# Per-block thresholds in the plan that orders TensorE's work in a pairwise-interaction tower

## The diff under test

Three places of the plan read their numbers from a table with one row for each block, where they had constants: the bar for sums (2.2, less 0.5 for each product pending over five), the bar for output pieces (2.2, less 0.7 for each piece they are behind their even pace) and the bar for turns (1.8). A sixth number shifts which of sums and outputs goes first when both are due. The forced cases (seven pending, pieces over 2 behind) stay, as do all other rules.

```diff
+PACE = [
+    (2.0, 0.4, 1.8, 1.0, 1.8, -0.6),
+    (2.6, 0.6, 2.2, 0.7, 1.6, -0.6),
+    (2.2, 0.2, 2.2, 0.8, 1.8, -0.4),
+    (2.6, 0.7, 2.8, 0.5, 2.0, -0.4),
+    (2.2, 0.2, 2.8, 0.5, 2.2, -0.6),
+]
...
+        sums_at, sums_by, top_at, top_by, turn_at, first = PACE[t]
...
-                if pending >= PSLOTS and can_near or late >= 0 and behind > 2.2 - 0.5 * late and late >= slow:
+                if pending >= PSLOTS and can_near or late >= 0 and behind > sums_at - sums_by * late and late >= slow + first:
...
-                elif slow > 0 and behind > 2.2 - 0.7 * slow or slow > 2:
+                elif slow > 0 and behind > top_at - top_by * slow or slow > 2:
                     make(where)
-                elif may_turn() and side <= pe and behind > 1.8:
+                elif may_turn() and side <= pe and behind > turn_at:
                     turn(where)
```

## The computation

```python
e = jnp.stack([tbl_0[ids[:, 0]], ..., tbl_31[ids[:, 31]]], axis=1)   # (2048, 32, 64)
idx_i, idx_j = np.triu_indices(32, k=1)                               # 496 pairs
left = jnp.einsum('bpd,pde->bpe', e[:, idx_i, :], L0_rec_W)           # L0_rec_W (496, 64, 64)
z = jnp.sum(left * e[:, idx_j, :], axis=-1)                           # (2048, 496)
h = jnp.concatenate([z, dense_ctx], axis=1)                           # (2048, 512)
h = jnp.maximum(h @ W_top1 + b_top1, 0.0)                             # 512
h = jnp.maximum(h @ W_top2 + b_top2, 0.0)                             # 256
y = h @ W_top3                                                        # (2048, 1)
```

## Baseline

| | before |
|---|---|
| time, median of 3 runs | 800.62 us (800.62 to 801.89) |
| the profiled execution: its time, its span | 801.06 us, 799.3 us |
| TensorE matmuls busy | 760.0 us (95%), 4468 instructions |
| VectorE busy | 651.5 us (82%), 769 instructions |
| ScalarE busy | 605.3 us (76%), 4620 instructions |
| GpSimd busy | 573.1 us (72%), 628 instructions |
| TensorE busy in the first 20, the next 50 us | 5.74, 41.99 us |

### One profiled run, no edit

One profiled execution on the slowest core, in us unless ns is written; L12 is line 12 of the kernel. 1 busy time (PEld: TensorE's weight loads), 2 busy tenths in 40 slices (PEclk: granted clock), 3 DMA queues, 4 the chain that ended last, 5 costly groups with the idle time before them and its releaser, 6 DMA issues. The chain is left out here.

```text
span 799.3 us, 16168 instructions
## 1 busy us (share of the span) xinstructions
PE 760.0 (95%) x4468; PEld 324.2 (41%) x4468; DVE 651.5 (82%) x769; ACT 605.3 (76%) x4620; POOL 573.1 (72%) x628
## 2 busy tenths in 40 slices
PE   2788899999999999999999999999999999999998
PEld 1455444444433333333334444443434433334333
DVE  1477788989986788899898888888887999999960
ACT  1456387898867786888899888889885787978942
POOL 6777777777777777777777777777777728778830
PEclk9999999999999999999999999999999999999999
DMA  4771221111122121111222121111123100100010
GB/s 133 210 255 28 54 47 28 47 28 28 48 54 54 28 53 28 28 28 28 56 54 54 27 55 27 27 28 27 27 55 80 28 11 1 27 2 1 2 29 1
DMA packets 27435, 36.45 MB, mean 46 GB/s; under 512 B 10608, under 2 KB 13856, under 8 KB 27344
## 3 DMA queue, kind: packets, MB, share of 16 engines
q0 software_dynamic: 16384, 16.81, 10.0%
q1 hardware_dynamic: 10672, 18.50, 7.9%
q10 hardware_dynamic: 288, 0.10, 0.0%
HBM read 26.97 MB, written 0.01 MB: 34 GB/s over the span
## 5 line engine op out<-in xcount | busy, mean ns | idle before, releaser
L911 ACT ACTIVATE cprods<-cprods 128x64 f32<-128x64 f32 x2236 | 535.3, 244 | 12.5 <-DVE cprods L1008 12.1
L911 ACT ACTIVATION_READ_ACCUMULATOR cprods<-cprods 128x1 f32 x2236 | 424.4, 190 | 0.0
L646 POOL DMA_INDIRECT raw<-in_tbl,idx x352 | 332.9, 946 | 108.3 <-issue 105.5
L999 DVE TENSOR_TENSOR prods<-left,x 128x1024 f32<-128x1024 f32 (+2 forms) x328 | 313.7, 983 | 62.9 <-PE left L732 50.6
L731 PE MATMUL left<-x,w 64*128 64x512 f32 (+2 forms) x656 | 274.7, 524 | 7.7 <-DVE cprods L1008 6.4
L1008 DVE TENSOR_TENSOR cprods<-left,kept 128x1024 f32<-128x1024 f32 x192 | 233.6, 1220 | 50.8 <-PE left L746 45.5
L732 PE MATMUL left<-x,w 64*128 64x512 f32 (+2 forms) x656 | 275.0, 524 | 0.0
L745 PE MATMUL left<-w,x 64*128 64x512 f32 x384 | 205.1, 619 | 2.7 <-DVE cprods L1008 1.4
L746 PE MATMUL left<-w,x 64*128 64x512 f32 x384 | 205.4, 620 | 0.0
L646 POOL DMA_INDIRECT kept<-in_tbl,idx x160 | 151.5, 947 | 51.8 <-issue 48.5
L731 PEld LDWEIGHTS left<-x,w 64*128 64x128 f32 x656 | 110.1, 191 | 139.3 <-issue 77.9
(11 more groups left out here) (47 smaller groups left out, 398.9 us busy)
## 6 DMA issues: line engine op xcount, KB each, us to landing
mixed<-x SPq DMA_DIRECT2D x48, 128.0 KB
raw<-in_tbl,idx POOLq DMA_INDIRECT x352
w<-in_w_pairs SPq DMA_DIRECT2D x5, 768.0 KB, 5.6
kept<-in_tbl,idx POOLq DMA_INDIRECT x160, 2.4
mixed<-x SPq DMA_DIRECT2D x16, 96.0 KB
w<-in_w_pairs SPq DMA_DIRECT2D x2, 640.0 KB, 4.0
w<-in_w_top SPq DMA_DIRECT2D x1, 1024.0 KB
w<-in_w_pairs SPq DMA_DIRECT2D x2, 448.0 KB, 3.2
```

What stands on the lines that cost most here:

```text
L646: pool.indirect_dma_start(rows, None, tables[2 * n + h], bass.IndirectOffsetOnAxis(ap=idx[:, i:i + 1], axis=0),).then_inc(landed, 16)
L911: last = nc.scalar.activation(one, one, ACT.Copy, accum_out=cz[:, c:c + 1])
L999: nc.vector.tensor_tensor(prods_both(q, wide), left_both(u, wide), by, ALU.mult).then_inc(prods_ready, 1)
```

## Expected

The prediction took TensorE to set the time from 120 us to the tail, with VectorE close behind. A twentieth of VectorE's 59.6 us of waits, 3 us, came off: 800.6 - 3 = 797.6 us, range 792.5 to 802.5.

## Measured

Run time went down by 1.0%.

The changed kernel takes 792.73 us (median of 3, 792.72 to 792.90) against 800.62 us before: a ratio of 0.9897, 95% interval 0.9874 to 0.9919, or 7.9 us less. The profiled execution took 792.72 us, its span 790.9 us.

A forecast was written before the change was run, and what follows sets the result against it.

The forecast's parts named there:

- the change removes no work and only moves when TensorE leaves the products: Whole kernel: no arithmetic or transfer removed; in the last four blocks the moment TensorE leaves the products moves.
- TensorE and VectorE pace each other: From 120 us to the tail: TensorE covers 98.31 and 99.95 of 100 us, VectorE 89.00 and 90.39.
- a run of products holds TensorE to VectorE's pace: In product runs: TensorE fills three left buffers, then is held to VectorE's multiplication of about 1.22 us.
- The sum: Whole kernel: 3 us of VectorE's waits for TensorE come off the path, 800.6 - 3 = 797.6 us.
- the twentieth: Between 120 and 780 us: estimated share of VectorE's 59.6 us of waits for TensorE that is saved, 3 us.
- a trim: In each block: both engines' waits are small enough that new thresholds can only trim them.
- more was hidden: Beyond TensorE's listed waits for VectorE, 6.4 and 1.4 us, more lies in late weight loads; no size given.
- the higher bars for sums and outputs: Sums in second and fourth blocks, outputs in last three: VectorE has more waiting before TensorE turns away; no separate size.
- The first block keeps its order: First block: order unchanged, as it has no sums by threshold, no outputs, and the same turn threshold.
- The other side: Sums held to seven pending come in forced bursts; TensorE's 7.8 us of waits grow by half, 804.5 us; slower 0.23.

## Looking back

### Why the prediction was right in direction and wrong in size

The prediction was 797.6 us, a gain of 3 us; the kernel takes 792.7, a gain of 7.9. The main cause is that TensorE waits less, inside its runs of products in the last block, for VectorE to empty one of the three PSUM buffers that it multiplies into (the left buffers): 11.5 us of such waits before, 6.2 after. (A run is a row of products with no other job of TensorE among them; a wait is what a step takes beyond the shortest distance between two starts.) A product step takes TensorE 0.86 us where nothing holds it, and VectorE one multiplication every 1.13 us. While a run is short, the buffers cover the difference. From about the fifth product on each step is held: in the last block such steps took 1.18 us on average before, and 31 of its 124 steps were of that kind, in runs of up to ten. The change has 22 of them, in runs of at most seven, at 1.10 us. When the multiplications of the last block were halved (1.22 to 0.69 us each), the same late steps took 0.91 us, the old order 789.1 us and the new one 786.5 us: the 7.9 us between the orders had shrunk to 2.6. That shows the cause of the larger part.

The rest is read from traces only. It lies mostly in the third block, which took 182.1 us instead of 185.6: waits ahead of its turns (the transposes of gathered rows), most of them for those rows to arrive, fell from 4.5 to 2.2 us, and those inside its runs from 1.5 to 0.8. The old order had 4.2 to 4.5 us of these turn waits in each of three traces, the new one 2.2 in each of three. In the second block nothing was gained: 1.3 of its 4.8 us of waits inside runs before came with a dip of TensorE's granted clock (0.57 from 99 to 103 us) that the trace of the changed kernel doesn't have.

The Trainium skill, page "VectorE: DVE Perf Modes", section The perf-mode tier table, gives a tensor_tensor in fp32 the slowest mode, in SBUF or from PSUM, and 2293 ns for 2048 elements in SBUF. Half of that is an estimate of 1147 ns for the 1024 elements here; the trace agrees, with multiplications that follow one another at 1.13 us.

Point by point:

- That the change removes no work and only moves when TensorE leaves the products: right. Sums, outputs and turns took TensorE the same in both kernels, 225.7 and 225.6 us in the last four blocks, and nearly all of the gain is in the product steps.
- That TensorE and VectorE pace each other, and that a run of products holds TensorE to VectorE's pace: right, and it was the key. It was then not used to size the gain.
- The sum, 3 us from a twentieth of the 59.6 us in which VectorE waits for TensorE: here the prediction failed. The term was mis-sized and taken from the wrong side, and the twentieth stood on no row. VectorE's waits did fall by 6.0 us, but they don't set the price: with bars higher than before in every block they also fell, by 4.2 us, and the kernel became slower (803.0 us). The price stood on TensorE's side, where the two listed waits for VectorE were 7.8 us. In the starts of its matmuls there were 18.6 us of waits inside the runs (17.3 without the dip of the clock), more than half of it covered by the matmuls' modelled ends, and the new order could take away far more than a trim: 5.4 of the 11.5 us in the last block. The prediction said that more was hidden and put no number to it.
- That the higher bars for sums and outputs are what helps: not borne out. All the new bars with the old precedence of sums and outputs brought 2.5 us (798.2 us). The prediction gave the precedence, the sixth number of a row, no part at all, and it counted the third block among those with a higher bar for outputs, where the table has a lower one (2.2 less 0.8 a piece). The new numbers of the third and fifth block alone brought 3.5 us, those of the second and fourth alone 3.1. What pays is the set: a row changes the turns done ahead and the sums pending that the next block starts with. With only the second and fourth block's numbers new, the last block, by its old numbers, still waited 2.5 us less in its runs.
- The first block keeps its order: right; it took TensorE 78.2 us before and 78.6 us after.
- The other side, sums held back until they are forced, so that the slots fill and TensorE waits more for VectorE: forced bursts did come, and did no such harm. In the last four blocks the plan has 24 bursts forced by seven pending products before and 28 with the change, which is faster. With bars higher than before in every block it has 26, and there the kernel became slower; the second block's waits inside runs were 7.3 us, where the old order has 3.5 without the dip of the clock. Whether the forced bursts made them is not shown.

That the direction came out right is in part luck, since it rested on the higher bars and on VectorE's waits; and the 792.7 us lie 0.2 us inside the stated range, which ended at 792.5.

Two things were not settled. The gain of the third block is read from the traces only; no run took it apart. And which bar in which block carries the most was not tried, nor the new precedence with the old bars. The plan's own clock foretold the gains of these five orders to within 3 us (8.5, 3.9, 2.8, 3.9 and 0.3 us forecast for the change, its two halves, the bars without the precedence and the bars raised in every block; 7.9, 3.5, 3.1, 2.5 and -2.3 measured). It picked out the best of them, but had the sign of the last one wrong, so it can't settle differences under some 3 us.

### What to carry to other kernels

Where one engine feeds another through a few buffers and is quicker by step, look at the lengths of its runs, not at its mean load: with nearly as many runs in the last block (28 and 30), but fewer products in fifth place or later of a run (31 and 22), 5.4 us of waits went away here. Measure such waits by the distance from one step's start to the next, against the shortest distance in the same trace, since busy shares and lists of waits showed a part of them only. Look at the granted clock of a stretch before you call its slow steps waits: one such stretch made 1.3 us of them here. A threshold in a fixed plan acts on all that stands behind it, so a set of thresholds is to be judged as a set.

### What the runs showed of the hardware that was not expected

Taking 52.9 us of work from VectorE's reductions (427 to 151 ns each) shortened the kernel by only 3 us, while halving the multiplications of the last block alone, some 0.53 us on each of 124, shortened it by 12 us. Half the elements cost 57% of the time (0.69 of 1.22 us). A reduction of 2 values in each of 4 segments still took 0.15 us. A short dip of TensorE's granted clock (0.57 over 4 us, after TensorE had been busy for about half of the 4 us before) stood in one trace and not in another of the same order in that block.
